# First iteration's row maxima by halves of the queries, memsets on GpSimd moved forward, last expert's products in another order

## The chip, the cores and the metric

The kernel runs on one core of one Trainium2 chip. The metric is device time in microseconds (us) for one execution of the whole program. The engines are called as the profile calls them: PE is TensorE, ACT is ScalarE, DVE is VectorE, POOL is GpSimd, SP is SyncE. SPq is SP's queue of DMA issues.

## What is computed

A layer norm without weights gives `xn` from x (2 batches, 1024 tokens, 128 features). Two branches take `xn` and are added to x. All is float32.

```python
def _L0_attn_ref(x, Wq, Wk, Wv, g_scale):      # 16 heads of 8, "cos" in the kernel
    q, k = _l2norm(q), _l2norm(k)
    scores = g_scale * jnp.einsum('bhqd,bhkd->bhqk', q, k)
    return jax.nn.softmax(scores, axis=-1) @ v

def _L0_ffn_ref(x, g1, g2, wq, wk, wv, wo, gate, w1, w2, w3):
    x = x + _attention(_rmsnorm(x, g1), wq, wk, wv, wo)   # rotary, causal, 16 query heads, 4 key heads
    x = x + _moe(_rmsnorm(x, g2), gate, w1, w2, w3)       # 4 experts, the best 2, hidden width 384
    return x
x = x + _L0_attn_ref(xn, ...) + _L0_ffn_ref(xn, ...)
```

## The kernel before

**Three stages.** The first normalises x, projects it and rounds the results into pairs of parts. The second runs both attentions. The third runs the experts. Each engine has its own hand-written program, and they meet at semaphores only.

**The attention loop.** There are 8 iterations (2 batches by 4 groups of 4 heads). An iteration has 52 score steps (`score_step`, line 1335): steps 0 to 31 are the cosine attention (two halves of the queries by 8 key tiles by two pairs of heads), steps 32 to 37 the causal attention of queries 0 to 511, steps 38 to 51 that of queries 512 to 1023. ACT takes the exponential of each step from PSUM (line 726), two pairs of banks being in use in turn, and PE multiplies the probabilities of a unit (both pairs of heads) with the values (`value_unit`, line 1354), two steps or more later.

**Row maxima.** Causal scores are shifted by the negated row maximum, which is carried as two extra rows of the transposed queries, `q_causal_t`. So before the causal steps of an iteration, its causal scores are computed a first time: 18 "max" jobs (`MAX_JOBS`), each of which fills two banks (line 1265) for DVE to reduce (line 891, or line 887 where the mask applies). Fills 4, 5 and 6 are the jobs of queries 0 to 511 and fills 0 to 3, 7 and 8 those of queries 512 to 1023. When the last job has been read, `shift_of_maxima` makes the two parts (lines 987 to 995), the "neg_max" job transposes them on PE (line 1298), DVE copies them to `neg_max_t` (line 974), and SP writes them with four DMAs into the rows of `q_causal_t` (line 471). PE waits for `neg_max_laid` at step 32.

**The order of jobs.** `jobs_of` gives each job a step. PE issues it right behind that step's scores (`fill_banks`), and DVE goes through the same list in the same order (`empty_banks`). All jobs share the banks 5, 6 and 7 in turn. Iterations 1 to 7 find 10 of their 18 max jobs done in the iteration before (`EARLY_STEPS`). Iteration 0 has all 18 of its own, at steps 6 to 27, and neg_max at step 29, besides the first ten of iteration 1 at 30 and later. "rope" and "cos" jobs transpose the next iteration's queries and keys, and "out" jobs the results.

**SP's order.** SP is one queue in program order. In iteration 0 it lays out the rope rows of iteration 1 (14 DMAs, line 420), waits for neg_max and writes the shifts (4 DMAs), and then lays out the cosine rows of iteration 1 (`lay_out_cos`, 20 DMAs, line 420) once its second "cos" job, at step 30, has been read.

**The way into the loop.** POOL clears the buffers and makes the constants at the start, rotates the rope inputs of four chunks (`rotate`, lines 549 to 556), and then clears the second pair of buffers: two memsets (`clear_rows(1)`), a cast that fills `q_cos_t[1]` (line 588) and a memset of `k_cos_t[1]` (line 590). DVE writes `xn` (line 825), and at the end of the stage the second parts (lines 875 and 869) of chunks 2 and 3. ACT waits for those before the exponentials of steps 2, 4 and 6, since the probabilities lie where the inputs of these parts were. PE runs `warm_up` products of 12 instructions at steps 2, 3 and 4.

**The end.** For each chunk of 512 tokens and each expert there are three blocks of hidden columns: `up` (lines 1425 and 1426), silu on ACT (line 775), the product on DVE (line 1201). `down` (line 1440) then makes 12 products, tile by tile, and `add_expert` (line 1189) adds four tiles into `x_tok`. The last chunk is stored by one DMA (line 480).

```python
if n % STEPS == COS_STEPS:
    pe.wait_ge(neg_max_laid, (it + 1) * LAID["neg_max"])
```

## Time and profile before

| | us |
|---|---|
| median of 3 runs | 668.68 (667.37 to 670.61) |
| the profiled execution | 668.55 |
| its span, first to last instruction | 666.8 |
| PE busy | 624.2 (94%) |
| ACT busy | 465.0 (70%) |
| DVE busy | 377.3 (57%) |
| POOL busy | 105.4 (16%) |
| PE's share of the chain that ended last | 77% |

The profile is of one execution. Its device time is 1.75 us more than its span. Busy times of PE are modelled, so a busy PE is not PE at its peak. The granted clock of PE was 0.995 of full speed over the span. The chain of waits follows the work back from the last instruction, at each step to what released it.

### The profile page before, as it was taken

The numbers are of one execution on the slowest core, as the hardware profiler recorded it, in microseconds if no ns is written. First come the engines' busy times: TensorE is split into PE (matmuls) and PEld (weight loads), VectorE is DVE, ScalarE is ACT, GpSimd is POOL, SyncE is SP. The second block draws the span as 40 slices with busy tenths as digits, with TensorE's granted clock in tenths as the row PEclk, the third lists the DMA queues.
The fourth block names the chain that finished last, engine by engine and source line by source line (L and its number), as shares of the span: only waits on it lengthen the run. The fifth ranks groups of instructions, "written<-read, shape, count | busy, mean of one in ns | idle before, by whom it ended". The sixth has DMA issues, their size and how long they took to land.

```text
span 666.8 us, 11655 instructions
## 1 busy us (share of the span) xinstructions
PE 624.2 (94%) x4222; PEld 289.9 (43%) x4222; DVE 377.3 (57%) x1094; ACT 465.0 (70%) x531; POOL 105.4 (16%) x257
## 2 busy tenths in 40 slices
PE   7878889999999999999999999999999899999996
PEld 6555333333333343333333333343333456565664
DVE  6897875564655556556555554655552366533433
ACT  1567768888898888889889888988988634422221
POOL 4584002102100310210021021022001310000000
PEclk9889999999999999999999999999999999999999
DMA  3002213113031220407222040221000000000000
GB/s 89 1 6 43 36 19 61 26 24 57 11 49 22 45 39 11 65 5 186 34 34 49 3 64 13 37 43 25 1 3 1 1 0 1 17 0 17 1 16 16
DMA packets 17527, 19.52 MB, mean 29 GB/s; under 512 B 6720, under 2 KB 14144, under 8 KB 17472
## 3 DMA queue, kind: packets, MB, share of 16 engines
q1 hardware_dynamic: 15072, 18.50, 15.6%
q8 instruction: 34, 0.56, 0.4%
q10 hardware_dynamic: 2400, 0.30, 0.3%
q14 instruction: 21, 0.17, 0.1%
HBM read 3.84 MB, written 1.05 MB: 7 GB/s over the span
## 4 chain that ended last, share of the span: by engine, by line
PE 77%; DVE 16%; issue 3%; ACT 2%; DMA 1%; SPq 0%; POOL 0%; DVEq 0%; ACTq 0%; POOLq 0%
PE ps L1354 28%; PE ps L1335 19%; PE ps L1440 7%; PE ps L1265 6%; PE ps L1425 5%; PE ps L1426 5%; PE ps L1302 3%; DVE neg_piece L891 3%; DVE masked_scores L887 3%; DVE out_t L1009 2%; PE ps L1288 1%; ACT probs L726 1%; PE ps L1284 1%; DVE probs L1201 1%; DVE xn L825 1%
## 5 line engine op out<-in xcount | busy, mean ns | idle before, releaser
L726 ACT ACTIVATE probs<-ps 128x1024 f32<-128x1024 f32 (+2 forms) x416 | 393.7, 991 | 73.9 <-PE ps L1335 68.3
L887 DVE CUSTOM_DVE_ANT_0 masked_scores<-ps,mask_q 128x384 bf16<-128x384 f32 (+3 forms) x256 | 111.6, 487 | 67.9 <-PE ps L1265 67.5
L1354 PE MATMUL ps<-probs,v_cos_pad 128*32 128x512 f32 x1024 | 136.4, 605 | 0.0
L1335 PE MATMUL ps<-q_cos_t,k_cos_t 64*128 64x512 f32 x512 | 121.2, 472 | 1.4 <-ACT probs L726 1.4
L601 POOL TENSOR_SCALAR_AFFINE_SELECT probs<-probs 128x512 f32<-128x512 f32 x64 | 40.5, 638 | 404.9 <-ACT probs L726 404.9
L1335 PEld LDWEIGHTS ps<-q_cos_t,k_cos_t 64*128 64x128 f32 x512 | 47.7, 184 | 116.8 <-ACT probs L726 75.1
L891 DVE TENSOR_REDUCE neg_piece<-ps 128x1 f32<-128x512 f32 x128 | 82.1, 684 | 20.0 <-PE ps L1265 20.0
L775 ACT ACTIVATE probs<-ps 128x512 f32<-128x512 f32 x48 | 28.5, 596 | 79.3 <-PE ps L1426 71.7
L1265 PE MATMUL ps<-k_causal_t,q_causal_t 33*128 33x512 f32 (+3 forms) x384 | 63.9, 370 | 18.5 <-DVE neg_piece L891 10.6
L1354 PE MATMUL ps<-probs,v_causal_pad 128*32 128x512 f32 (+3 forms) x768 | 78.5, 496 | 0.3 <-POOL probs L601 0.3
L1335 PE MATMUL ps<-q_causal_t,k_causal_t 64*128 64x512 f32 (+3 forms) x384 | 72.4, 404 | 3.9 <-ACT probs L726 2.3
L1201 DVE TENSOR_TENSOR probs<-probs,ps 128x512 f32<-128x512 f32 x48 | 32.9, 686 | 63.5 <-ACT probs L775 59.0
L1335 PEld LDWEIGHTS ps<-q_causal_t,k_causal_t 64*128 64x128 f32 x384 | 34.5, 184 | 76.9 <-issue 43.5
L1425 PE MATMUL ps<-probs,parts_cos 128*128 128x512 f32 x96 | 49.5, 598 | 0.2
L1265 PEld LDWEIGHTS ps<-k_causal_t,q_causal_t 33*128 33x128 f32 x384 | 34.9, 186 | 32.7 <-DVE neg_piece L891 18.4
L1440 PEld LDWEIGHTS ps<-parts_rope,probs 128*128 128x128 f32 x384 | 44.5, 192 | 10.6 <-DVE probs L1201 10.6
L1426 PE MATMUL ps<-probs,parts_cos 128*128 128x512 f32 x96 | 49.0, 592 | 0.0
L1440 PE MATMUL ps<-parts_rope,probs 128*128 128x128 f32 x384 | 45.9, 276 | 2.1 <-DVE probs L1201 2.0
L1009 DVE COPY out_t<-ps 128x512 f32<-128x512 f32 x32 | 22.1, 690 | 34.1 <-PE ps L1354 34.1
L1354 PEld LDWEIGHTS ps<-probs,v_cos_pad 128*32 128x32 f32 x1024 | 20.1, 108 | 34.2 <-issue 25.6
L907 DVE RECIPROCAL recip<-ps 128x16 f32<-128x16 f32 x32 | 8.2, 258 | 43.2 <-PE ps L1302 43.2
L1426 PEld LDWEIGHTS ps<-probs,parts_cos 128*128 128x128 f32 x96 | 18.2, 190 | 23.0 <-issue 23.0
(153 smaller groups left out, 468.6 us busy)
## 6 DMA issues: line engine op xcount, KB each, us to landing
q_causal_t<-parts_t_rope SPq DMA_DIRECT2D x64, 64.0 KB
q_cos_t<-parts_t_cos SPq DMA_DIRECT2D x56, 64.0 KB
k_cos_t<-parts_t_cos SPq DMA_DIRECT2D x28, 64.0 KB
k_cos_t<-parts_t_cos SPq DMA_DIRECT2D x56, 32.0 KB
parts_cos<-in_w SPq DMA_DIRECT2D x2, 768.0 KB, 5.5
x_tok<-in_x SPq DMA_DIRECT2D x4, 256.0 KB, 4.1
k_causal_t<-parts_t_rope SPq DMA_DIRECT2D x16, 64.0 KB
k_causal_t<-parts_t_rope SPq DMA_DIRECT2D x32, 32.0 KB
```

The lines of the kernel that those rows point to most:

```text
L601: pool.affine_select(out=triangle, in_=triangle, compare_op=ALU.is_ge, fill=0.0, base=0, pattern=[[0, GROUP], [1, P]], channel_multiplier= ...
L726: act.activation(step_probs(n), step_scores(n), ACT.Exp).then_inc(probs_ready, 1)
L887: ins = dve.tensor_tensor_reduce(out=masked_scores[:, head % 2, at:at + keys], in0=scores, in1=mask_q[:, BANK - keys:BANK], scale=-1.0, sc ...
L891: ins = dve.tensor_reduce(to, scores, AX.X, ALU.max, negate=True)
L1009: dve.tensor_copy(out_t[:, half * BANK:(half + 1) * BANK], acc).then_inc(sums_copied, 1)
L1201: dve.tensor_tensor(hidden[e % 2][:, h, :], gated[k % 2], ps[:, 2 + k % 2, :], ALU.mult)\
L1265: ins = pe.matmul(aux(m + i)[:, at - keys:at], rounded(q_causal_t[it % 2][rows, pair, t * P:(t + 1) * P]), rounded(k_causal_t[it % 2][rows ...
L1335: ins = pe.matmul(slot(n)[:, i, at:at + width], rounded(keys[:, j * P:(j + 1) * P]), rounded(queries[:, q0:q0 + width]), start=True, stop= ...
L1354: ins = pe.matmul(acc[32 * h:32 * h + 32, lo:], v, unit_probs(n)[:, h, lo:], start=j == 0, stop=True, skip_group_check=True)
L1425: pe.matmul(ps[:, k % 2, :], w_1[:, e, h * P:(h + 1) * P], tokens, start=True, stop=True)
L1426: pe.matmul(ps[:, 2 + k % 2, :], w_3[:, e, h * P:(h + 1) * P], tokens, start=True, stop=True)\
L1440: ins = pe.matmul(ps[:, 4 + e % 2, t * DIM:(t + 1) * DIM], hidden[e % 2][:, h, t * P:(t + 1) * P], w_2[:, e * HT + h, :], start=h == 0, st ...
```

## The change

- `FIRST_MAX_STEPS`: in iteration 0 the six max jobs of queries 0 to 511 come first (steps 6 to 14) and their shift is made, transposed at step 17 and written. The other twelve go to steps 16 to 33, and their shift is transposed at step 35.
- The shifts of iteration 0 are written by 8 DMAs for each half, one row of 512 queries each, where 4 DMAs wrote all. SP's order in iteration 0 is then: rope rows of iteration 1, shifts of half 0, cosine rows of iteration 1, shifts of half 1.
- PE waits at step 32 for the first 8 of these DMAs and at step 38 for all 16.
- The early jobs of iteration 1 go to steps 36 to 51 (`FIRST_EARLY_STEPS`). The rope jobs move from 12 and 15 to 13 and 15, the cos jobs from 28 and 30 to 27 and 30.
- `warm_up` runs at step 2 only.
- POOL: `clear_rows(1)` and the memset of `k_cos_t[1]` go to the start of the program, ahead of `choose`. The cast into `q_cos_t[1]` waits until DVE has written the second parts of all four chunks.
- The last expert of the last chunk (`last_down`) takes its 12 products block by block of hidden columns instead of tile by tile, into four banks. The first two blocks need the hidden product next to last only. DVE adds each tile as it is done, and two DMAs of two tiles store them.

```diff
-FIRST_MAX_STEPS = (6, 7, 8, 10, 11, 13, 14, 16, 17, 18, 19, 20, 21, 22, 23, 25, 26, 27)
...
+FIRST_MAX_JOBS = (tuple(n for n, (pair, fill) in enumerate(MAX_JOBS) if fill in (4, 5, 6)),
+                  tuple(n for n, (pair, fill) in enumerate(MAX_JOBS) if fill not in (4, 5, 6)))
+FIRST_MAX_STEPS = ((6, 8, 9, 11, 12, 14), (16, 18, 19, 21, 22, 24, 25, 26, 28, 29, 31, 33))
+FIRST_EARLY_STEPS = (36, 38, 40, 42, 43, 45, 46, 48, 49, 51)
+HALF_1_STEP = COS_STEPS + 6
...
-        out += [(step, 0, ("max", 0, n)) for n, step in enumerate(FIRST_MAX_STEPS)]
-        out += [(24, 0, ("out", 0, 0)), (29, 0, ("neg_max", 0, 0)), (12, 0, ("rope", 1, 0)), (15, 0, ("rope", 1, 1))]
-        out += [(step, 0, ("cos", 1, n)) for n, step in enumerate((28, 30))]
+        for half in range(2):
+            out += [(step, 0, ("max", 0, n)) for n, step in zip(FIRST_MAX_JOBS[half], FIRST_MAX_STEPS[half])]
+        out += [(17, 0, ("neg_max", 0, 0)), (35, 0, ("neg_max", 0, 1)), (24, 0, ("out", 0, 0))]
+        out += [(13, 0, ("rope", 1, 0)), (15, 0, ("rope", 1, 1)), (27, 0, ("cos", 1, 0)), (30, 0, ("cos", 1, 1))]
...
-        out += [(step, 0, ("max", it + 1, n)) for n, step in enumerate(EARLY_STEPS)]
+        out += [(step, 0, ("max", it + 1, n)) for n, step in enumerate(EARLY_STEPS if it else FIRST_EARLY_STEPS)]
...
+    return it + 2
...
-LAID = {"cos": 16 * 5 * GROUP, "rope": 16 * (2 * GROUP + 6), "neg_max": 16 * GROUP}
+LAID = {"cos": 16 * 5 * GROUP, "rope": 16 * (2 * GROUP + 6), "neg_max": 16 * GROUP, "first_neg_max": 16 * 2 * GROUP}
...
+    return min(shifts, 2) * LAID["first_neg_max"] + max(shifts - 2, 0) * LAID["neg_max"]
...
+        last_banks = (5, 6, 7, 0)
...
+            def lay_out_first_shifts(half):
+                sp.wait_ge(aux_read, fills_through("neg_max", 0, half))
+                for h in range(GROUP):
+                    for s in range(HALVES):
+                        row = (h % 2) * HEAD_ROWS + SHIFT_ROW + s
+                        first = 2 * SEQ_TILES * h + SEQ_TILES * s + CT * half
+                        sp.dma_start(q_causal_t[0][row:row + 1, h // 2, half * BANK:(half + 1) * BANK],
+                                     neg_max_t[first:first + CT, :]).then_inc(neg_max_laid, 16)
...
+                if it == 0:
+                    lay_out_first_shifts(0)
+                    lay_out_cos(1)
+                    lay_out_first_shifts(1)
+                    continue
                 sp.wait_ge(aux_read, fills_through("neg_max", it, 0))
                 for h in range(GROUP):
                     row = (h % 2) * HEAD_ROWS + SHIFT_ROW
...
-            for c in range(CHUNKS):
+            for c in range(CHUNKS - 1):
...
+            for t in range(TILES - CT, TILES, 2):
+                b, t0 = divmod(t, SEQ_TILES)
+                dst = out[b, t0 * P:(t0 + 2) * P, :].rearrange("(t p) d -> p t d", p=P)
+                sp.wait_ge(experts_done["last_tiles_summed"], t + 2 - (TILES - CT))
+                sp.dma_start(dst, x_tok[:, t * DIM:(t + 2) * DIM].rearrange("p (t d) -> p t d", t=2))\
+                  .then_inc(experts_done["stored"], 16)
+            sp.wait_ge(experts_done["stored"], 16 * (CHUNKS + 1))
...
             clear_rows(0)
+            clear_rows(1)
+            pool.memset(k_cos_t[1][:, :, :], 1.0).then_inc(rows_cleared, 1)
             pool.memset(choose[:, :, :], 0.0).then_inc(choices_made, 1)
...
-            clear_rows(1)
+            pool.wait_ge(cos_halves, CHUNKS)
+            pool.wait_ge(rope_halves, CHUNKS)
             pool.wait_ge(cos_shift_steps, 9)
             pool.tensor_copy(rounded(q_cos_t[1][:, :, :]), rest_of_q[:, :].unsqueeze(2).to_broadcast([P, 2, SEQ]))\
                 .then_inc(rows_cleared, 1)
-            pool.memset(k_cos_t[1][:, :, :], 1.0).then_inc(rows_cleared, 1)
...
-                    if it >= 1:
-                        dve.wait_ge(neg_max_laid, it * LAID["neg_max"])
+                    shifts = shifts_of(it) - 1 if it else a
...
                     dve.wait_ge(aux_filled, m + 1)
                     dve.tensor_copy(neg_max_t[:, :], aux(m)[0:2 * GROUP * SEQ_TILES, 0:P]).then_inc(aux_read, 1)
...
-                    if a == len(MAX_JOBS) - 1:
-                        shift_of_maxima(m + 2, it)
+                    if it == 0 and a in (FIRST_MAX_JOBS[0][-1], FIRST_MAX_JOBS[1][-1]):
+                        half = a == FIRST_MAX_JOBS[1][-1]
+                        shift_of_maxima(m + 2, half + 0, slice(half * CT, (half + 1) * CT))
+                    elif a == len(MAX_JOBS) - 1:
+                        shift_of_maxima(m + 2, it + 1, slice(0, SEQ_TILES))
...
-            def shift_of_maxima(read, it):
+            def shift_of_maxima(read, shifts, tiles):
                 dve.wait_ge(aux_read, read)
-                dve.tensor_tensor(neg_max[:, :, :], neg_piece[:, :, :, 0], neg_piece[:, :, :, 1],
+                dve.tensor_tensor(neg_max[:, :, tiles], neg_piece[:, :, tiles, 0], neg_piece[:, :, tiles, 1],
                                   ALU.min).then_inc(neg_max_steps, 1)
...
-                dve.wait_ge(neg_max_steps, it * 3 + 1)
-                if it:
-                    dve.wait_ge(aux_filled, fills_through("neg_max", it - 1, 0))
-                dve.tensor_copy(rounded(halves[:, 0]), neg_max[:, :, :]).then_inc(neg_max_steps, 1)
...
+                dve.wait_ge(neg_max_steps, shifts * 3 + 1)
+                if shifts:
+                    dve.wait_ge(aux_filled, fills_through("neg_max", max(shifts - 2, 0), 1 if shifts == 2 else 0))
+                dve.tensor_copy(rounded(halves[:, 0, :, tiles]), neg_max[:, :, tiles]).then_inc(neg_max_steps, 1)
...
-                dve.wait_ge(experts_done["down_products"], c * EXPERTS + (e + 3))
+                last = (c, e) == (CHUNKS - 1, EXPERTS - 1)
+                if not last:
+                    dve.wait_ge(experts_done["down_products"], c * EXPERTS + (e + 3))
...
+                    if last:
+                        dve.wait_ge(experts_done["last_tiles"], t + 1)
+                    bank = last_banks[t] if last else 4 + e % 2
                     ins = dve.scalar_tensor_tensor(
-                        out=acc_t, in0=ps[:, 4 + e % 2, t * DIM:(t + 1) * DIM], scalar=comb[:, at:at + 1], in1=acc_t,
+                        out=acc_t, in0=ps[:, bank, t * DIM:(t + 1) * DIM], scalar=comb[:, at:at + 1], in1=acc_t,
                         op0=ALU.mult, op1=ALU.add)
-                ins.then_inc(experts_done["outputs_summed"], 1)
+                    if last:
+                        ins.then_inc(experts_done["last_tiles_summed"], 1)
+                if not last:
+                    ins.then_inc(experts_done["outputs_summed"], 1)
...
-                    if a == 0:
+                    if a == (0 if it else FIRST_MAX_JOBS[0][0]):
...
-                    pe.wait_ge(neg_max_steps, it * 3 + 3)
+                    pe.wait_ge(neg_max_steps, 3 * (shifts_of(it) if it else a + 1))
...
                 if n == 2:
                     pe.wait_ge(other_rows_copied, 4)
-                if 2 <= n <= 4:
                     warm_up(WARM_UP, 5)
                 if n % STEPS == COS_STEPS:
-                    pe.wait_ge(neg_max_laid, (it + 1) * LAID["neg_max"])
+                    pe.wait_ge(neg_max_laid, neg_max_through(shifts_of(it) if it else 1))
+                if n == HALF_1_STEP:
+                    pe.wait_ge(neg_max_laid, neg_max_through(2))
...
+            def last_down():
+                c, e = CHUNKS - 1, EXPERTS - 1
+                pe.wait_ge(experts_done["outputs_summed"], c * EXPERTS + (e + 1))
+                for h in range(HT):
+                    pe.wait_ge(experts_done["hidden"], c * (EXPERTS * HT) + (e * HT + max(h, 1) + 3))
+                    for t in range(CT):
+                        ins = pe.matmul(ps[:, last_banks[t], t * DIM:(t + 1) * DIM],
+                                        hidden[e % 2][:, h, t * P:(t + 1) * P], w_2[:, e * HT + h, :],
+                                        start=h == 0, stop=h == HT - 1, skip_group_check=True)
+                        if h == HT - 1:
+                            ins.then_inc(experts_done["last_tiles"], 1)
...
                 if c < CHUNKS - 1:
                     up(c + 1, 0)
-                down(c, EXPERTS - 1)
+                    down(c, EXPERTS - 1)
+            last_down()
```

## Rows read from the trace of the kernel before

**Rows 1.** Windows: us, busy PE, PEld, DVE, ACT, POOL (instructions), clock, DMA, GB/s.

```profile
62.19:96.38 34.19, 29.63 (x215) 11.33 (x211) 28.03 (x90) 23.80 (x25) 0.00 (x0) 1.00 0.15 24
```

**Rows 2.** Timeline of PE (start, length, instructions): steps 6, 30, 32, 38, 52.

```profile
62.19 0.50 PE L1335 MATMUL ps<-q_cos_t,k_cos_t 64*128 64x512 f32 x2
...
96.38 0.50 PE L1335 MATMUL ps<-q_cos_t,k_cos_t 64*128 64x512 f32 x2
...
99.88 0.50 PE L1335 MATMUL ps<-q_causal_t,k_causal_t 64*128 64x512 f32 x2 [0.75 <-DMA q_causal_t<-neg_max_t]
...
105.88 0.50 PE L1335 MATMUL ps<-q_causal_t,k_causal_t 64*128 64x512 f32 x2
...
121.27 0.39 PE L1335 MATMUL ps<-q_cos_t,k_cos_t 64*128 64x512 f32 x2
```

**Rows 3.** Waits of PE, 60 to 96.5 us: total, times, longest.

```profile
PE ps L1265 <- DVE neg_piece L887: 3.1, 4, 1.0
PE ps L1265 <- DVE neg_piece L891: 1.5, 3, 0.6
```

**Rows 4.** Groups by form, 60 to 100 us: busy us, mean ns, idle before.

```profile
L891 DVE TENSOR_REDUCE neg_piece<-ps 128x1 f32<-128x512 f32 x18 | 11.6, 685 | 3.8 <-PE ps L1265 3.8
...
L1265 PE MATMUL ps<-k_causal_t,q_causal_t 33*128 33x512 f32 x26 | 5.6, 427 | 1.6 <-DVE neg_piece L891 0.9 <-DVE neg_piece L887 0.7
```

**Rows 5.** Timeline of SPq: first and last issues of the cosine rows.

```profile
98.60 1.94 SPq L420 DMA_DIRECT2D k_cos_t<-parts_t_cos  x3
...
110.26 1.17 SPq L420 DMA_DIRECT2D q_cos_t<-parts_t_cos  x2
```

**Rows 6.** Line 471: ns min/median/max of its 32 issues.

```profile
L471 SPq DMA_DIRECT2D q_causal_t<-neg_max_t x32: 610/628/698, 95.8 to 496.5; - x32
```

**Rows 7.** Chain of waits: landing of the last shift DMA.

```profile
97.88 1.95 DMA q_causal_t<-neg_max_t
```

**Rows 8.** Timeline of POOL: `choose`, and beside the first score steps.

```profile
6.59 0.57 POOL L512 MEMSET choose<- 128x512 f32 x1
...
53.49 2.60 POOL L588 CAST q_cos_t<-rest_of_q 128x2048 fp32r<-128x2048 f32 x1
56.04 1.81 POOL L590 MEMSET k_cos_t<- 128x2048 f32 x1
```

**Rows 9.** Timeline of DVE beside the first score steps.

```profile
54.26 2.91 DVE L875 TENSOR_TENSOR parts_cos<-probs,parts_cos 128x1024 fp32r<-128x1024 f32 x1
57.09 0.81 DVE L869 TENSOR_TENSOR parts_rope<-probs,parts_rope 128x640 fp32r<-128x640 f32 x1
59.21 1.23 DVE L875 TENSOR_TENSOR parts_cos<-probs,parts_cos 128x1024 fp32r<-128x1024 f32 x1 [1.30 <-ACT parts_cos L672]
```

**Rows 10.** Timeline of ACT: the exponential of step 2.

```profile
57.21 1.03 ACT L726 ACTIVATE probs<-ps 128x1024 f32<-128x1024 f32 x1 [2.20 <-DVE parts_cos L875]
```

**Rows 11.** Timeline of DVE: `xn` of chunk 0 and of chunk 3.

```profile
9.25 1.11 DVE L825 TENSOR_SCALAR xn<-x_tok,s_mean,scales 128x128 f32<-128x128 f32 x4
...
21.19 2.91 DVE L825 TENSOR_SCALAR xn<-x_tok,s_mean,scales 128x128 f32<-128x128 f32 x4
```

**Rows 12.** Timeline of PE: the same eight products twice.

```profile
12.85 2.96 PE L1236 MATMUL ps<-w_qk,probs 128*128 128x416 f32 x8
...
28.70 4.76 PE L1236 MATMUL ps<-w_qk,probs 128*128 128x416 f32 x8 [2.10 <-DVE probs L836]
```

**Rows 13.** Windows, inside the second group of products.

```profile
30.00:31.50 1.50, 1.50 (x3) 0.68 (x2) 1.50 (x2) 0.31 (x1) 1.50 (x2) 0.50 0.00 0
```

**Rows 14.** Timeline, end of the program, DVE and PE.

```profile
659.25 0.69 DVE L1201 TENSOR_TENSOR probs<-probs,ps 128x512 f32<-128x512 f32 x1 [1.03 <-ACT probs L775]
659.86 1.12 DVE L1189 SCALAR_TENSOR_TENSOR x_tok<-ps,comb,x_tok 128x128 f32<-128x128 f32 x4
...
659.99 2.94 PE L1440 MATMUL ps<-parts_rope,probs 128*128 128x128 f32 x24 [1.41 <-DVE probs L1201]
...
662.98 1.13 DVE L1189 SCALAR_TENSOR_TENSOR x_tok<-ps,comb,x_tok 128x128 f32<-128x128 f32 x4 [2.00 <-PE ps L1440]
```

## What the change was predicted to do

> **What bounds the kernel now.** I read the window over the stretch in question first. Between step 6 and step 30 of iteration 0, 34.19 us, PE is busy 29.63, DVE 28.03 and ACT 23.80 [rows 1]. Nothing there is full, and both PE and DVE are close, so the question is who waits for whom. The timeline of PE gives the boundaries: step 6 at 62.19, step 30 at 96.38, step 32 (first causal step) at 99.88, step 38 (first of the second half of the queries) at 105.88, and step 52, where iteration 1 begins, at 121.27 [rows 2]. The waits of PE name the loss: max fills waited for DVE to read the banks, 3.1 us behind line 887 and 1.5 us behind line 891, 4.6 us in all [rows 3]. Step 32 carries a wait for the shift DMAs too [rows 2], though a short one. Last I read SP's queue. It is busy for 12.8 us with the 20 DMAs of iteration 1's cosine rows, from 98.60 to 110.26 + 1.17 = 111.43, but nobody waits behind them before the change [rows 5]. After it, someone does.
>
> **The way into the loop.** POOL's cast into `q_cos_t[1]` starts at 53.49 and takes 2.60 [rows 8]. DVE's second part of chunk 2 started beside it and took 2.91, the same instruction for chunk 3 took 1.23 [rows 9], and ACT's exponential of step 2 starts at 57.21 on exactly its end [rows 10]. With the cast held until all second parts are written, 2.91 - 1.23 = 1.7 us go. ACT's next pieces (step 2, two first parts, steps 3 to 5) are then back to back, so nothing else is late there: step 6 moves by **-1.7**. Bounds are 0 and -1.7. The cast itself now runs beside DVE's first row maxima. I count nothing for it, as those read PSUM and DVE is not yet late; at worst the first jobs lose its 2.6 us [rows 8], which the spread jobs behind absorb in part.
>
> The memsets that move forward (two of `clear_rows(1)`, one of `k_cos_t[1]`, 1.81 us for the last [rows 8]) now stand ahead of `choose`, whose memset began at 6.59 [rows 8]. They take 1.81 x 2.5 = 4.5 us by their sizes, so POOL is in them until about 11.1. `choose` is ready that much later, near 13.5, and PE reads it after 46 us: no cost. But DVE writes `xn` of chunk 0 from 9.25, four instructions in 1.11 us, and the four of chunk 3, beside POOL's tensor products, took 2.91 us: 1.8 us lost to POOL [rows 11]. No row shows this instruction beside a memset. Bounds: 0 (line 869 ran in 0.81 beside the memset of `k_cos_t` [rows 8, 9]) and +1.8. I take **+1.8**, since the row with the same instruction is the nearer one, and all that follows up to the loop hangs on `xn` of chunk 0. The Trainium skill has a rule for both rows ("SBUF — State Buffer", section "Who interferes with whom"): a DVE instruction with two SBUF inputs contends only with a POOL instruction that reads SBUF, but a copy, cast or `tensor_scalar` in a two-port mode contends with any, and whoever comes second waits for the whole instruction. The trace agrees for the product beside a memset (0.81 us, free) and for the `tensor_scalar` beside a product (2.91 against 1.11); no run here shows the `tensor_scalar` beside a memset. By that rule the moved memsets cost the 1.8, and they undo the gain of the cast.
>
> The 24 warm-up products of steps 3 and 4 go. PE waited for ACT there, so they save nothing. They were PE's only work in part of that stretch, and without them PE is silent between step 4, which goes when the exponential of step 2 is done, near 57, and step 5, which goes when that of step 3 is, near 59. After such a silence, 2.10 us long, the clock fell once: eight products took 2.96 us at 12.85 and 4.76 us at 28.70 [rows 12], and inside the second group the granted clock was 0.50, the lower level of 1.2 GHz [rows 13]. So 0 or +1.8; I take 0, because ACT has the longer chain there, and leave it to the range.
>
> **Step 6 to step 30.** Eighteen max jobs before step 28 become 16 before step 30. A job's two products are 0.43 us busy each and overlap each other and their neighbours [rows 4], so about 0.3 of PE a job: two less are -0.6. Of the 4.6 us of waits for DVE [rows 3] I expect 3.6 to go: the spacing goes from 1.2 to 1.5 steps a job, some 1.9 us, against 2 x 0.685 = 1.37 of DVE a job [rows 4]. DVE still has 28.03 - 2 x 1.37 = 25.3 us of work in 30 us, so local waits of 1 us stay. The extra shift (three small instructions, a transpose and a copy) hides beside them. Sum **-4.2**, bounds -0.6 and -5.2. Step 30 comes at 96.38 - 1.7 + 1.8 - 4.2 = 92.3.
>
> **Step 32 and its wait.** By then steps take 1.25 us. The neg_max job at 17 is read near 77, SP has been in the 14 rope DMAs since about 75.2 and leaves them near 84.2 (14 x 0.64), and 8 shift DMAs later, at 0.63 each [rows 6], it is 89.3; they have landed by 91. Step 32 comes near 95, so this is hidden by about 4 us. Without this cover it would cost what is missing, one for one.
>
> **Step 38 is the new wait.** The 8 DMAs of the second shifts stand in SP's queue behind `lay_out_cos(1)`, which cannot start before the cos job at step 30 is read. From step 30 to the first of its issues took 98.60 - 96.38 = 2.2 us [rows 2, 5]; the 20 issues take 12.8 [rows 5]; the eighth shift DMA is issued 7 x 0.63 = 4.4 later [rows 6]; landing takes 1.95 from there [rows 7]. Sum: 92.3 + 2.2 + 12.8 + 4.4 + 2.0 = 113.7. Without it PE would be at step 38 after the 105.88 - 96.38 = 9.5 us of before, less the wait of 0.75 at step 32 and one max job, so near 92.3 + 8.5 = 100.8 [rows 2]. Hence it stands about **13 us**, and everything behind step 38 on PE (scores, early max jobs, value products) stands with it; ACT and DVE run dry. Step 38 moves by 113.7 - 105.88 = **+7.8**. No row shows the issue of so small a DMA (one row from four pieces of 512 bytes): the two shortest here take 1.17 / 2 = 0.58 [rows 5], the longest of line 471 takes 0.70 [rows 6], and since the new ones are a quarter of those of line 471 I let the lower end go to half of their time, 0.31. That is 2.2 us less or 0.5 more. What is gained before step 30 is already in the 92.3, and nothing gained between steps 30 and 38 can help, as SP's queue alone sets step 38.
>
> **Step 38 to step 52** took 15.39 [rows 2]. Nine early jobs instead of six stand in it: 3 x 0.3 = **+0.9** [rows 4]. PE starts after a silence of 13 us, longer than those after which the clock fell; I price the slow restart with the pair in [rows 12], **+1.8**, bounds 0 and 1.8. Iteration 1 has the same jobs as before, and its rows were laid out by 108, so the delay passes on whole.
>
> **The end.** The last hidden product is done at 659.25 + 0.69; the 12 products take 2.94 from 659.99; four adds follow, 1.13 from 662.98, to 664.1, and the store behind them [rows 14]. After the change eight of the products (2.94 x 8 / 12 = 2.0) can run from about 658.6, when the last `up` leaves PE. The four of the last block follow in 1.0, near 660.6 to 661.5. DVE is then the bound: adds of expert 2 from 659.86 for 1.12 [rows 14], the four last ones until about 662.1. That is 664.1 - 662.1 = **-2.0**. The second store is issued then and takes as long as the one before. Bounds: 0 and -2.9, the whole of the products.
>
> **Sum** against the profiled execution of 668.55: +7.8 + 0.9 + 1.8 - 2.0 = +8.5, so **677.1 us**. That execution stands 0.13 below the median, which I leave out.
>
> **Rivals.**
> - *The memsets don't hold `xn`.* Speaks for it: line 869 beside a memset [rows 8, 9]. All else as above: 677.1 - 1.8 = 675.3.
> - *The stretch stays dear*: DVE's 25 us, in a row with three banks, leave 3 us more of waits than I think, or the clock falls before step 6 (+1.8 [rows 12]). Either gives 679 to 682.
> - *The other side: no stall at step 38.* The issues can begin 2.2 us after step 30 and must end 2 us before step 38, 8.5 us after step 30. If the 28 passed in these 4.3 us, at 0.15 us an issue, step 38 would be met near 100.8 and the clock would hold: 100.8 - 105.88 = -5.1, + 0.9 - 2.0 = -6.2, so 662.3. It decides before that: the sum is nothing when step 38 comes at 105.2, with 8.7 us for the 28, or 0.31 an issue. Against it stands 12.8 / 20 = 0.64 an issue, for the same DMAs [rows 5], and 0.63 for the shifts [rows 6]. If only some of the terms are at their good ends (stretch at -5.2, no hold, issues of 0.31, no slow clock, -2.9 at the end), the time is 677.1 - 1.0 - 1.8 - 2.2 - 1.8 - 0.9 = 669.4, which counts as no change.
> - *The halves don't do what they say*, step 38 being met and step 32 late instead: needs the first shifts 4 us later than worked out; it would shift SP's whole queue, and the end is the same stall, later. I fold it into the dear case.
>
> **How the numbers follow.** Forecast 0.50, memsets free 0.27, dear stretch or clock 0.12, most terms good 0.07, no stall 0.04. The range reaches from the memset case with a little more gained (677.1 - 1.8 - 2.8 = 672.5) to the dear case (681). A measurement of this kernel can tell about 0.5%, 3.3 us, from no change: above 672.0 counts as slower, below 665.3 as faster. Slower 0.90, within 0.07, faster 0.03.
>
> **What would show it.** In the profile after: PE's longest wait in the loop is at line 1335 for the DMA into `q_causal_t`, 12 to 14 us, at step 38, ending near 114; ACT is idle as long; the granted clock falls behind it. SP issues 20 line-420 DMAs and at once 8 shift DMAs. The waits of line 1265 on DVE fall from 4.6 to about 1. DVE's line 875 takes 1.2 both times, and line 825 of chunk 0 takes about 2.9 or starts late; if it takes 1.11, the first rival holds. At the end the two stores are issued 2 us earlier against the last silu. The prediction is wrong if PE passes step 38 without a wait of several us: then SP's order is not what I read.

## The result, and the profile after

| | before | after |
|---|---|---|
| median, us | 668.58 of 4 runs (667.37 to 670.61) | 680.06 of 4 runs (678.66 to 683.0) |
| ratio after / before | | 1.0171 (95% interval 1.0133 to 1.0208) |
| the profiled execution, us | 668.55 | 678.66 |
| its span, us | 666.8 | 676.9 |
| granted clock over the span | 0.995 | 0.985 |

The change makes the kernel slower by 11.5 us of median, and the interval of the ratio lies wholly above 1. The page of the profile after, its busy line and two of its lines by 40 slices (each digit a tenth, 16.9 us a slice), shows at once that this is no new work:

```profile
PE 621.9 (92%) x4199; PEld 287.8 (43%) x4199; DVE 378.5 (56%) x1098; ACT 465.0 (69%) x531; POOL 105.3 (16%) x257
...
PE   6868982999999999999999999999999899999998
...
PEclk9999996999999999999999999999999999999999
```

PE has 2.3 us less to do than before (624.2), DVE 1.2 more, ACT the same, and still the span is 10.1 longer. One slice stands out, the seventh (101.5 to 118.4 us): PE is busy for two tenths of it, and the clock in it is 0.6. In the timeline of PE (start, length, instructions, and in brackets the idle time before them and who ended it) the lines that answer to [rows 2] are these, steps 6, 30, 32 and 38, and the start of iteration 1:

```profile
64.23 0.49 PE L1395 MATMUL ps<-q_cos_t,k_cos_t 64*128 64x512 f32 x2
...
94.65 0.49 PE L1395 MATMUL ps<-q_cos_t,k_cos_t 64*128 64x512 f32 x2
...
97.33 0.73 PE L1395 MATMUL ps<-q_causal_t,k_causal_t 64*128 64x512 f32 x4
...
116.04 0.79 PE L1395 MATMUL ps<-q_causal_t,k_causal_t 64*128 64x512 f32 x2 [12.17 <-DMA q_causal_t<-neg_max_t]
...
133.98 0.39 PE L1395 MATMUL ps<-q_cos_t,k_cos_t 64*128 64x512 f32 x2
```

Step 38 follows a silence of 12.17 us that a DMA into `q_causal_t` ended. The DMA queue of SP in that stretch tells what that DMA stood behind:

```profile
86.50 4.99 SPq L487 DMA_DIRECT2D q_causal_t<-neg_max_t  x8
96.56 1.94 SPq L442 DMA_DIRECT2D k_cos_t<-parts_t_cos  x3
...
108.24 1.17 SPq L442 DMA_DIRECT2D q_cos_t<-parts_t_cos  x2
109.45 5.39 SPq L487 DMA_DIRECT2D q_causal_t<-neg_max_t  x8
```

From 96.56 SP issues the 20 cosine rows without a gap until 109.4, then at once the 8 shift DMAs. The chain of waits passes through the same place: by line, for 90 to 120 us, and its last pieces before step 38.

```profile
by line: SPq L442 40.1%; SPq L487 13.7%; PE ps L1414 11.4%; PE ps L1395 9.3%; issue 6.0%; DMA q_causal_t<-neg_max_t 5.8%; PE ps L1324 5.8%; PE ps L1343 4.0%; DVE parts_t_cos L1003 2.3%; DVE masked_scores L933 2.3%; DVE neg_piece L933 0.3%; 
...
96.56 0.56 SPq L442
...
109.45 0.64 SPq L487
...
113.26 0.57 SPq L487
113.84 0.42 issue
114.25 1.75 DMA q_causal_t<-neg_max_t
```

From 96.56 to 114.25, for 17.7 us, the chain is SP's issuing. Before the change nobody waited for the 20 cosine rows, and only the issues of the four shift DMAs, from 95.80 to 97.84, were on the chain.

With the boundaries of [rows 2] and those above, the 10.1 us are split as follows. "Predicted" is the working ahead of the result.

| stretch | before | after | difference | predicted |
|---|---|---|---|---|
| start to step 0 of the loop | 51.72 | 55.74 | +4.0 | +1.8 |
| step 0 to step 6 | 10.47 | 8.49 | -2.0 | -1.7 |
| step 6 to step 30 | 34.19 | 30.42 | -3.8 | -4.2 |
| step 30 to step 38 | 9.50 | 21.39 | +11.9 | +11.9 |
| step 38 to iteration 1 | 15.39 | 17.94 | +2.5 | +2.7 |
| iteration 1 to the last hidden product | 538.67 | 538.50 | -0.2 | 0 |
| from there to the end of the span | 6.86 | 4.42 | -2.4 | -2.0 |

**The first row** is the one that differs. In the timeline of DVE after the change the four `xn` of chunk 0 take the 1.11 us of [rows 11], but they start at 11.28 and not at 9.25, because two small instructions ahead of them were held:

```profile
6.78 1.65 DVE L856 TENSOR_SCALAR s_mean<-s_mean 128x8 f32<-128x8 f32 x1
6.87 1.58 DVE L858 TENSOR_SCALAR roots<-s_var 128x8 f32<-128x8 f32 x1
...
11.28 1.11 DVE L871 TENSOR_SCALAR xn<-x_tok,s_mean,scales 128x128 f32<-128x128 f32 x4
```

POOL's timeline has the first moved memset under them, from 6.60 to 8.41:

```profile
6.60 1.81 POOL L551 MEMSET q_causal_t<- 128x2048 f32 x1
```

The next two memsets keep POOL busy until 11.1. On PE the wait for the first `xn` is longer for that, and the first projection then takes 4.52 us where it took 2.96 [rows 12], at a granted clock of 0.50, the level of 1.2 GHz. Timeline of PE, and a window inside these eight products (us, busy PE, PEld, DVE, ACT, POOL, clock, DMA, GB/s):

```profile
12.45 0.66 PE L1285 MATMUL ps<-ident,xn 128*128 128x128 f32 x4 [2.06 <-DVE xn L871]
14.43 0.83 PE L1285 MATMUL ps<-ident,xn 128*128 128x128 f32 x4 [1.32 <-DVE xn L871]
15.04 4.52 PE L1295 MATMUL ps<-w_qk,probs 128*128 128x416 f32 x8
```
```profile
15.00:16.50 1.50, 1.50 (x5) 0.79 (x4) 1.43 (x9) 0.60 (x1) 0.00 (x0) 0.50 0.00 0
```

So of the +4.0, 2.0 are the later `xn`, and 4.52 - 2.96 = 1.6 the clock. The last 0.4 is the clock too: the eight transposes of the rope inputs just ahead of the loop take 1.90 us and took 1.47. And not all of the 2.0 is the hold. Line 856 starts at 6.78, where its counterpart before started at 6.45, and with the memsets back at their old place (a_late_memsets, below) it starts at 6.81. So 0.3 us have nothing to do with the memsets, and the hold is 1.7.

**Steps 0 to 6.** DVE's second parts of chunks 2 and 3 both take 1.2 us now, at 58.00 and 61.26, and POOL's cast starts at 63.34, behind them. **Steps 6 to 30.** The waits of PE for DVE, 4.6 us in [rows 3], are 2.3 from 64 to 94.6:

```profile
PE ps L1324 <- DVE neg_piece L933: 1.4, 2, 0.7
PE ps L1324 <- DVE neg_piece L937: 0.9, 2, 0.6
```

**Behind step 38** the granted clock is still that of the silence, 0.50 or 1.2 GHz, and from 121 us it is full again. Windows of after:

```profile
110.00:115.00 5.00, 0.00 (x0) 0.00 (x0) 0.00 (x0) 0.00 (x0) 0.00 (x0) 0.50 0.09 16
115.00:119.00 4.00, 2.96 (x14) 1.07 (x16) 1.29 (x2) 1.02 (x1) 0.00 (x0) 0.50 0.01 3
...
121.00:125.00 4.00, 3.43 (x34) 1.34 (x28) 3.78 (x7) 3.26 (x4) 0.00 (x0) 1.00 0.00 0
```

**The end**, answering to [rows 14]: all 24 products of the last two experts are through by 673.8, the adds follow tile by tile, and the first of the two stores is issued 0.5 us before the last add is done.

```profile
670.96 2.86 PE L1513 MATMUL ps<-parts_rope,probs 128*128 128x128 f32 x24
672.39 2.28 DVE L1245 SCALAR_TENSOR_TENSOR x_tok<-ps,comb,x_tok 128x128 f32<-128x128 f32 x8
674.19 0.89 SPq L523 DMA_DIRECT2D out_dram<-x_tok  x2
```

### The profile page after: what moved, and what is told of

Read it like the earlier page. It is cut to its first block, busy times and chain, and to the rows that moved or that the text cites. A ratio compares the mean times of both kernels' runs of the same rounds, so it can differ in the third digit from the quotient of the medians.

```text
span 676.9 us, 11630 instructions
## 1 busy us (share of the span) xinstructions
PE 621.9 (92%) x4199; PEld 287.8 (43%) x4199; DVE 378.5 (56%) x1098; ACT 465.0 (69%) x531; POOL 105.3 (16%) x257
## 4 chain that ended last, share of the span: by engine, by line
PE 77%; DVE 14%; SPq 2%; ACT 2%; issue 2%; DMA 1%; POOL 0%; DVEq 0%; ACTq 0%; POOLq 0%
PE ps L1414 28%; PE ps L1395 19%; PE ps L1500 6%; PE ps L1324 6%; PE ps L1485 5%; PE ps L1486 5%; PE ps L1361 2%; DVE neg_piece L937 2%; DVE masked_scores L933 2%; DVE out_t L1060 2%; SPq L442 2%; PE ps L1347 1%; ACT probs L772 1%; PE ps L1343 1%; DVE probs L1260 1%
## 5 line engine op out<-in xcount | busy, mean ns | idle before, releaser
L1395 PE MATMUL ps<-q_causal_t,k_causal_t 64*128 64x512 f32 (+3 forms) x384 | 72.9, 408 | 16.0 <-DMA q_causal_t<-neg_max_t 12.2
L1500 PEld LDWEIGHTS ps<-parts_rope,probs 128*128 128x128 f32 x360 | 41.7, 192 | 8.3 <-DVE probs L1260 8.3
L1500 PE MATMUL ps<-parts_rope,probs 128*128 128x128 f32 x360 | 42.9, 276 | 0.7 <-DVE probs L1260 0.6
```

The source lines that it names most:

```text
L1395: ins = pe.matmul(slot(n)[:, i, at:at + width], rounded(keys[:, j * P:(j + 1) * P]), rounded(queries[:, q0:q0 + width]), start=True, stop= ...
L1500: ins = pe.matmul(ps[:, 4 + e % 2, t * DIM:(t + 1) * DIM], hidden[e % 2][:, h, t * P:(t + 1) * P], w_2[:, e * HT + h, :], start=h == 0, st ...
```

## The experiments

The theory: the order in SP's queue makes the stall at step 38 and with it the loss, the moved memsets cost at the start, and three small gains are real: the later cast, the wider spacing of the max jobs ("the spread") and the new end. Its rivals: something else delays step 38 or the start, or the gains are only moved. In the diffs the unchanged line is the context. The ratios are against the kernel before, run beside each kernel on the same chip: its medians there were 670.61, 669.8 and 668.76 in the three groups of runs. Medians of one kernel differ by up to 2 us between groups, so a difference of one or two us is read from the stretches of a profile and not from medians.

### One line of SP's order swapped (a_swap)

The kernel after the change, with the shifts of half 1 ahead of the cosine rows:

```diff
                     lay_out_first_shifts(0)
-                    lay_out_cos(1)
                     lay_out_first_shifts(1)
+                    lay_out_cos(1)
```

> The changed kernel with one edit in SP's order of iteration 0: the shifts of half 1 go ahead of iteration 1's cosine rows. Theory (step 38 waits because 20 DMAs of about 0.64 us stand ahead of the 8 shift DMAs): the shifts are issued as soon as neg_max of half 1 is read, near 101.6 us on the changed kernel's clock, the last of them 4.8 us later, landed near 108.2. Step 38 moves from 116.0 to about 108.2 (-7.8), a wait of about 4 us stays in front of it, and the cosine rows land near 122, ahead of step 52 near 125, so nothing new is late. Span 676.9 - 7.8 = 669.1, up to 1.3 us less if the clock no longer falls at step 38; about 670 us. Rival A (the wait is the price of the halves themselves, or of landing under the traffic of the rows): step 38 stays within 2 us of 116. Rival B (the cosine rows, now later, are waited for at step 52 instead): step 38 improves, but step 52 carries a wait on cos rows of several us and the total gains under 3 us.

Measured: 672.31 us (671.12 to 673.09, 10 runs), ratio 1.0038 (1.0017 to 1.0059). One line gives back 7.8 us of the 11.5. PE at step 38, and the queue of SP:

```profile
109.87 0.79 PE L1395 MATMUL ps<-q_causal_t,k_causal_t 64*128 64x512 f32 x2 [3.78 <-DMA q_causal_t<-neg_max_t]
```
```profile
88.47 20.31 SPq L487 DMA_DIRECT2D q_causal_t<-neg_max_t  x16
108.88 1.95 SPq L442 DMA_DIRECT2D k_cos_t<-parts_t_cos  x3
```

Step 30 to step 38 is 13.0 us (21.4 before the swap), and nobody waits for the cosine rows, which are now issued from 108.88 on. The 3.78 us that stay are the path of half 1 itself: its neg_max is made only at step 35, and 8 issues and a landing follow. So 8.4 us of the stall of 12.2 were the order of the queue, and 3.8 are the late neg_max of half 1.

### The memsets back at their old place (a_late_memsets)

```diff
             clear_rows(0)
-            clear_rows(1)
-            pool.memset(k_cos_t[1][:, :, :], 1.0).then_inc(rows_cleared, 1)
...
                 rotate(c)
+            clear_rows(1)
+            pool.memset(k_cos_t[1][:, :, :], 1.0).then_inc(rows_cleared, 1)
```

> The changed kernel with the three memsets put back behind the rotation of the last chunk, all else as changed (the cast still waits for the second parts). Theory (the memsets at the start hold DVE's tensor_scalar instructions for 2.0 us, and the longer silence of PE lets its clock fall in the first projection, another 1.7 us): the loop's first score step comes back from 55.7 to about 51.7 us, DVE's line 856 takes 0.2 again instead of 1.65, the eight products of the first projection take 2.96 instead of 4.52. All that follows is shifted by -4.0: about 674.7 us. Rival (the delay at the start is of another origin, such as x landing 0.24 us later in this profile, or it is made good before the loop): the loop starts within 1 us of 55.7.

Measured: 677.67 us (676.15 to 680.8, 4 runs), ratio 1.0111 (1.0065 to 1.0157). `xn` starts at 9.76, line 856 takes 0.32, and step 0 comes at 54.16 where 55.74 was. That is 1.6 us, not the 4.0 that the theory wanted, for the clock fell in the first projection all the same, where PE had waited less than in the kernel after:

```profile
10.93 0.66 PE L1285 MATMUL ps<-ident,xn 128*128 128x128 f32 x4 [1.21 <-DVE xn L871]
12.87 0.66 PE L1285 MATMUL ps<-ident,xn 128*128 128x128 f32 x4 [1.29 <-DVE xn L871]
13.36 4.65 PE L1295 MATMUL ps<-w_qk,probs 128*128 128x416 f32 x8
```

The hold is the memsets' work: `xn` starts 1.5 us earlier without it. The fallen clock need not be: it comes in one execution and stays away in another of nearly the same shape.

### More warm-up products before the first projection (a_warm32)

```diff
-EARLY_WARM_UP, BETWEEN_CHUNKS, WARM_UP = 23, 8, 6
+EARLY_WARM_UP, BETWEEN_CHUNKS, WARM_UP = 32, 8, 6
```

> The changed kernel with 32 instead of 23 warm-up products at PE's start (9 x 0.24 = 2.2 us more), which fills the silence of 2.06 us that the held xn left. This parts the 3.8 us between 9.25 and the first read of the projections (17.99 before, 21.75 after) into hold and clock. Theory (2.0 us hold, the rest a fallen clock): the granted clock stays at full speed over the first projection, its eight products take 2.96 instead of 4.52, the loop starts about 1.6 us earlier than 55.7, near 54.1; xn of chunk 0 still begins at 11.3. Rival (the clock fell for the second silence, between the transposes at 13 to 14.4 us, or the products were slow for another reason): the eight products still take 4.5.

Measured: 676.67 us (676.22 and 677.12, 2 runs), ratio 1.0104 (1.0046 to 1.0162). `xn` starts at 11.26 as in the kernel after. PE's silence ahead of the first transposes is 1.26 us instead of 2.06, and the projection is at full clock:

```profile
12.43 0.65 PE L1285 MATMUL ps<-ident,xn 128*128 128x128 f32 x4 [1.26 <-DVE xn L871]
14.90 2.96 PE L1295 MATMUL ps<-w_qk,probs 128*128 128x416 f32 x8
```

Step 0 comes at 53.15, 2.6 us earlier. The two terms of the +4.0 are separate: here the hold is whole and the clock's part is gone, and more than gone, since the granted clock is full from 47.5 to 53 us too, where the kernel before had 0.76 from 45 to 52. But with a_late_memsets beside it (1.21 us of silence, fallen; 1.26 here, not fallen) one execution cannot show that the extra products kept the clock. The median of two runs, 3.4 us better, speaks for it. Against it stand the kernels best and best_warm3 (below), which are the same up to the loop, both with 26 products: in best the eight products take 2.96 behind a silence of 1.10, in best_warm3 the clock fell behind a shorter one.

```profile
10.94 0.66 PE L1285 MATMUL ps<-ident,xn 128*128 128x128 f32 x4 [0.60 <-DVE xn L871]
...
13.44 4.58 PE L1295 MATMUL ps<-w_qk,probs 128*128 128x416 f32 x8
```

All profiles together say more of what the moved memsets cost. With the memsets behind the rotation (before, a_late_memsets, b_cast, b_end, best, best_warm3, b_cast_end_warm3) the eight products are slow in five of seven profiles (4.08 to 4.65 us), and step 0 comes at 53.2 on average (51.72 to 54.20). With the memsets at the start (after, a_swap, a_warm32, a_warm_steps, b_memsets) they are slow in four of five (4.11 to 4.88), and step 0 comes at 54.8 (53.15 to 56.10). The difference is 1.7 us, the size of the hold. The fallen clock comes with either order, and the profiled execution of the kernel before is one of the two of seven that were spared.

### The warm-up products of steps 3 and 4 back (a_warm_steps)

```diff
                     pe.wait_ge(other_rows_copied, 4)
+                if 2 <= n <= 4:
                     warm_up(WARM_UP, 5)
```

> The changed kernel with the warm-up products of steps 3 and 4 put back. In two of five profiles without them (the two edited kernels whose step 5 to step 6 took 2.5 us) the granted clock fell between 60 and 70 us, in the changed kernel's own profile it did not. Theory (without the products PE is silent for 1.8 us before step 5, and the clock falls there in some executions, worth 1.2 us to step 6): the clock is 1.00 from 55 to 97 us, step 5 to step 6 takes 1.4 us, and the median is 0.5 to 1 us below the changed kernel's 680. Rival (the products cost or gain nothing, the clock falls with or without them): no difference in the median, and low clock between 60 and 70 us may still show.

Measured: 681.3 us (678.9 to 682.77, 4 runs), ratio 1.0163 (1.0115 to 1.0211): no gain. Step 0 to step 6 takes 9.40 us, where the kernel after takes 8.49. The clock is 1.00 there, and the 24 products stand in PE's way instead, since ACT no longer comes late: it waits 1.15 us for the scores behind them. Of the four profiles without these products, two have a granted clock of 0.83 from 60 to 70 us (a_swap, a_late_memsets) and two have 1.00 (after, a_warm32).

### The memsets alone (b_memsets)

The kernel before with its two `clear_rows(1)` memsets and that of `k_cos_t[1]` ahead of `choose`, the cast where it was:

```diff
             clear_rows(0)
+            clear_rows(1)
+            pool.memset(k_cos_t[1][:, :, :], 1.0).then_inc(rows_cleared, 1)
             pool.memset(choose[:, :, :], 0.0).then_inc(choices_made, 1)
```

> The kernel before with the memsets alone moved to the start, nothing else changed. The cast then follows the rotation at once, some 2.7 us earlier against DVE than before. Theory (memsets cost 2.0 hold and 1.7 clock; the cast, earlier, holds a short DVE instruction and the second part of chunk 2 runs free): xn of chunk 0 begins at about 11.3, the loop starts about 4.0 later, at 55.7, and step 6 about 2.5 later than 62.19, near 64.9; about 671 us, slower. Rival (memsets on POOL don't hold DVE; it was a drift of the profile): loop starts at 51.7, total about 667, as the second part of chunk 2 now runs free.

Measured: 670.89 us (670.28 to 676.28, 10 runs), ratio 1.0028 (1.0003 to 1.0054). The hold is there as in the kernel after:

```profile
6.64 1.78 DVE L810 TENSOR_SCALAR s_mean<-s_mean 128x8 f32<-128x8 f32 x1
...
11.26 1.11 DVE L825 TENSOR_SCALAR xn<-x_tok,s_mean,scales 128x128 f32<-128x128 f32 x4
```

Step 0 comes at 54.53 and step 6 at 63.95 (62.19 before). The loop starts 2.8 us late and not the 4.0 of the theory; the eight products take 4.11 here. The memsets' move also takes the cast out of the way of DVE's second part of chunk 2: the cast follows the rotation at 54.31, holds a short instruction instead (line 858, 0.87 us), and line 875 takes 1.22. Step 0 to step 6 is 9.42, and part of what the memsets cost comes back in it.

### The memsets behind `choose` (b_memsets_behind_choose)

The same three memsets, behind `choose` instead of ahead of it, so that they meet `xn` itself. This measures the row that the prediction had not:

```diff
                     pool.tensor_copy(rounded(to), of).then_inc(choices_made, 1)
+            clear_rows(1)
+            pool.memset(k_cos_t[1][:, :, :], 1.0).then_inc(rows_cleared, 1)
```

> The kernel before with the three memsets placed behind choose, at about 8.9 to 13.4 us, POOL's idle stretch in the profile of before. This puts a memset beside line 825 itself, as the prediction had it. Theory (a tensor_scalar of DVE on SBUF is held by any instruction of POOL, a memset too): the tiny ones at 6.5 us are free, line 825 of chunk 0 takes 2.5 to 3 us instead of 1.11 or is cut by holds of up to 1.8 us each, PE's first transposes come 1.5 to 3 us later, chunk 1 is held too; loop start 2 to 5 us late. Rival (only the very small operations of 8 columns were held, by another cause): line 825 takes 1.1 twice and the loop starts as before.

Measured: 672.89 us (671.9 to 677.97, 8 runs), ratio 1.0059 (1.0031 to 1.0086). DVE, and POOL beside it:

```profile
9.75 4.40 DVE L825 TENSOR_SCALAR xn<-x_tok,s_mean,scales 128x128 f32<-128x128 f32 x4
```
```profile
9.06 1.81 POOL L508 MEMSET q_causal_t<- 128x2048 f32 x1
10.80 0.96 POOL L509 MEMSET k_causal_t<- 128x1024 f32 x1
11.69 1.81 POOL L533 MEMSET k_cos_t<- 128x2048 f32 x1
```

The four instructions, 1.11 us before, take 4.40. The first alone takes 3.83, from 9.75 to 13.58, and the last memset ends at 13.50: it was held through all three memsets. That is 3.3 us more, nearly twice the term of the sum. Step 0 comes at 56.09 (51.72 before). The prediction had set beside this step the rule of the Trainium skill's "SBUF — State Buffer", section "Who interferes with whom": a `tensor_scalar` in a two-port mode contends with any POOL instruction, and the one that comes second is blocked for the whole of the other. This trace and that of the kernel after agree (3.83, 1.65 and 1.58 us), and here the hold goes beyond the one instruction that was under way.

### The cast alone (b_cast)

```diff
+            pool.memset(k_cos_t[1][:, :, :], 1.0).then_inc(rows_cleared, 1)
+            pool.wait_ge(cos_halves, CHUNKS)
+            pool.wait_ge(rope_halves, CHUNKS)
             pool.wait_ge(cos_shift_steps, 9)
```

> The kernel before with one edit: POOL's cast into the second query buffer comes last and waits until DVE has written the second parts of all four chunks; the memsets stay behind the rotation. Theory: DVE's second part of chunk 2 (line 875) takes 1.22 instead of 2.91, step 6 comes 1.7 us earlier against step 0 than the 10.47 us before, so 8.8; total -1.7, ratio 0.9975. Rival (another piece, such as ACT's write of the first parts or the landing of the rope rows, is late next): step 0 to step 6 stays above 10.

Measured: 669.34 us (667.27 to 673.65, 10 runs), ratio 0.9994 (0.9965 to 1.0022). Both second parts take 1.22 us, yet step 0 to step 6 is 9.38 us (10.47 before) and not the 8.8 of the theory. The timeline of PE says why, and that of ACT who pays (its last line waits for PE):

```profile
58.53 1.06 PE L1356 MATMUL ps<-probs,v_cos_pad 128*32 128x512 f32 x8
59.53 1.60 PE L1220 MATMUL ps<-ident 128*128 128x128 f32 x12
61.06 0.73 PE L1337 MATMUL ps<-q_cos_t,k_cos_t 64*128 64x512 f32 x4
```
```profile
62.01 2.86 ACT L728 ACTIVATE probs<-ps 128x1024 f32<-128x1024 f32 x3 [0.99 <-PE ps L1337]
```

The 12 warm-up products, free while ACT was late, now stand between PE and the scores. So 1.1 us come of the cast alone in this stretch, and the removal of the warm-ups carries the rest of the 2.0. In the whole time the 1.1 does not show: the interval of the ratio includes 1, and the fastest runs of both kernels take 667.27. In the profiled execution it is lost again at once, for the granted clock is 0.66 from 80 to 90 us, and step 6 to step 32 takes 40.5 us (37.7 before).

### The end alone (b_end)

The kernel before with `last_down`, its adds by tile and the two stores of the change.

```diff
-                down(c, EXPERTS - 1)
+                    down(c, EXPERTS - 1)
+            last_down()
```

> The kernel before with the last expert's products by blocks of hidden columns and the two stores, nothing else. Theory: from the end of the last hidden product to the end of the span 4.4 us instead of 6.86 (2.0 from DVE's adds, 0.4 from the half-sized last store), total -2.4, ratio 0.9964. Rival (the gain needs the later phase of the changed kernel, or the products in four banks are slower): over 6 us.

Measured: 666.33 us (665.0 to 669.04, 10 runs), ratio 0.9951 (0.9926 to 0.9977). The span ends 665.7 - 661.21 = 4.5 us behind the last hidden product, 6.86 before: 2.4 us. The ratio agrees within its interval (1.5 to 5.0 us).

### All at their best place (best)

The kernel after, with what the runs above suggest: SP's order swapped, the jobs of half 1 packed to steps 16 to 30 and its neg_max at 32, the cos jobs behind it, memsets late, warm-ups of steps 3 and 4 back, 26 early warm-up products.

```diff
-FIRST_MAX_STEPS = ((6, 8, 9, 11, 12, 14), (16, 18, 19, 21, 22, 24, 25, 26, 28, 29, 31, 33))
+FIRST_MAX_STEPS = ((6, 8, 9, 11, 12, 14), (16, 18, 19, 20, 22, 23, 24, 26, 27, 28, 29, 30))
...
-        out += [(17, 0, ("neg_max", 0, 0)), (35, 0, ("neg_max", 0, 1)), (24, 0, ("out", 0, 0))]
-        out += [(13, 0, ("rope", 1, 0)), (15, 0, ("rope", 1, 1)), (27, 0, ("cos", 1, 0)), (30, 0, ("cos", 1, 1))]
+        out += [(17, 0, ("neg_max", 0, 0)), (32, 0, ("neg_max", 0, 1)), (24, 0, ("out", 0, 0))]
+        out += [(13, 0, ("rope", 1, 0)), (15, 0, ("rope", 1, 1)), (33, 0, ("cos", 1, 0)), (34, 0, ("cos", 1, 1))]
```

> The changed kernel with: shifts of half 1 ahead of the cosine rows on SP; the twelve max jobs of half 1 at steps 16 to 30 instead of 16 to 33, neg_max of half 1 at 32 instead of 35, the two cos jobs at 33 and 34; the memsets back behind the rotation; the warm-up products of steps 3 and 4 back, and 26 instead of 23 at PE's start. Theory: step 38 waits 12.2 us in the changed kernel because of the queue (3.8 left with the order swapped) and needs about 7 us from the reading of neg_max; three steps earlier leave 0 to 1.5 us. Span: 666.8 - 2.0 (cast) - 2.4 (end) - 3.5 (spread) + 0 to 1.5 (step 38) + 1.0 (more jobs behind it) = about 661 us, time about 662.5, ratio 0.988 to 0.993. Rival (DVE becomes the bound between steps 16 and 30, 12 jobs in 15 steps): the waits of PE on the max reads come back, up to 3 us, and the time is 665 to 667.

Measured: 666.88 us (665.38 to 668.13, 12 runs), ratio 0.995 (0.9926 to 0.9975). Faster than before, but by no more than b_end gives alone, and not the 662.5 of the theory; the time is the rival's. The stall is gone:

```profile
103.64 0.50 PE L1396 MATMUL ps<-q_causal_t,k_causal_t 64*128 64x512 f32 x2 [0.35 <-DMA q_causal_t<-neg_max_t]
```

Step 6 (61.68) to step 38 is 41.96 us, 43.69 before: 1.7 gained. But step 38 to iteration 1 (120.12) is 16.48, 15.39 before: 1.1 lost again. Windows from step 6 to iteration 1, of before and of this kernel:

```profile
62.19:121.27 59.08, 52.54 (x389) 20.61 (x387) 42.58 (x121) 43.25 (x47) 6.25 (x23) 1.00 0.20 33
```
```profile
61.68:120.12 58.44, 52.44 (x386) 20.73 (x388) 43.48 (x125) 43.59 (x47) 6.61 (x24) 1.00 0.21 33
```

PE's work is the same 52.5 us. What was gained in front was work put behind, and PE is short of time there too; only 0.6 us is really saved. PE still waits 2.8 and 1.5 us for DVE's reads in this stretch (2.6 and 3.1 before), since the jobs stand nearly as close together as before.

### Half of the warm-up products (best_warm3, b_cast_end_warm3)

In both, 6 of the 12 warm-up products stay at each of steps 3 and 4. The first is `best` with that alone, the second the kernel before with the cast last and the new end.

```diff
                 if 2 <= n <= 4:
-                    warm_up(WARM_UP, 5)
+                    warm_up(WARM_UP if n == 2 else 3, 5)
```

> The combined kernel (order on SP swapped, half 1 earlier, memsets late, last expert by blocks) with 3 instead of 6 warm-up products at steps 3 and 4. Theory: 0.9 us less than with six, ratio about 0.9935, so the halves give nothing over the kernel with the cast, the end and 3 products alone, because the max jobs moved out of the stretch before step 32 are done behind it. Rival (the halves are worth something of their own, since step 6 to step 52 took 58.4 instead of 59.1): ratio 1 us below that of the other kernel, 0.992.

> The kernel before with the cast last, the last expert by blocks, and 3 instead of 6 warm-up products at steps 3 and 4. With all six, step 0 to step 6 took 9.4 us in every profile with a free second part; without any it took 8.5 to 8.7, or 9.8 where the clock fell. Theory (six products stand in the way of step 4 and 5's scores once the second part is free, three fit in the wait for ACT and still hold the clock): step 0 to step 6 takes 8.5 to 8.7, clock 1.00 from 55 to 70; total -1.9 - 2.4 = -4.3 against before, ratio 0.9935. Rival (three products are too few for the clock): it falls between 60 and 70 in the profile or the spread of the runs grows, and the ratio is 0.995 or above, like the end alone.

Measured: best_warm3 664.39 us (664.23 to 666.85, 6 runs), ratio 0.9922 (0.9896 to 0.9947), the fastest kernel of the study: 0.8% below before, and by the medians 2.3% below the changed one. Step 0 to step 6 is 8.52 us (9.37 in best). At the same granted clock of 0.995 best takes 665.4 to 665.6 and best_warm3 664.2 to 664.5, so the half of the products is worth 1.1 us, near the 0.9 expected, and the rest of the 2.5 between the medians is the clock. b_cast_end_warm3 669.9 us (665.16 to 670.96, 12 runs), ratio 0.9998 (0.9978 to 1.0018), though it has the same gain to step 6 (8.65) and the same end. Windows of the two from 80 to 90 us, first the one without the halves, then best_warm3:

```profile
80.00:90.00 10.00, 8.59 (x48) 2.75 (x44) 6.34 (x29) 4.15 (x5) 0.00 (x0) 0.66 0.35 55
```
```profile
80.00:90.00 10.00, 8.90 (x62) 3.07 (x62) 6.90 (x13) 6.60 (x8) 0.00 (x0) 1.00 0.36 58
```

In the first the clock fell to 0.66 in mid-loop, where 18 jobs stand close together and PE waits for DVE, and step 6 to step 32 takes 40.6 us (37.7 before). Most of its runs have a granted clock of 0.987 and take 669.9, one has 0.997 and takes 665.16, no less than the fastest of b_end (665.0). The same fall stands in the profile of b_cast, the other kernel with the late cast and the old order of jobs, and in no profile with the old order and the early cast or with the new order. What the spread of the jobs buys may be this rather than its 0.6 us of waits. No run changes the spread alone with all else as in best_warm3, so that reason is argued, not shown.

## Why the prediction was right, point by point

Predicted 677.1 (672.5 to 681.0); 678.66 in the profiled execution, 680.06 in the median.

- **The stall at step 38: right in mechanism, place and size.** Step 30 to step 38 was put at 2.2 + 12.8 + 4.4 + 2.0 = 21.4 us and took 21.39. Its terms: 1.9 from step 30 to the first issue (94.65 to 96.56), 12.9 for the 20 cosine rows (until 109.45), 4.4 for seven shift DMAs (until 113.83), 2.2 until the eighth has landed. The one open term, the small DMAs, came out on the value taken: 0.63 from issue to issue, for a quarter of the bytes. The wait itself was 12.2 where about 13 was said. Step 38 came at 116.04 and not 113.7 only because step 30 came 2.35 later. a_swap showed that 8.4 us of the wait are the order alone.
- **What stands behind step 38: right.** +2.5 for +2.7 (jobs and fallen clock together). In best, with the same nine early jobs and the clock held, the stretch takes 16.48 us, so the jobs are about 1.1 (0.9 predicted) and the clock about 1.5 (1.8 predicted).
- **Steps 6 to 30: right,** -3.8 for -4.2, with 2.3 us of waits for DVE left where 1 was expected. It counts in full here only because step 38 hangs on SP's queue, which starts from step 30: the jobs that were moved behind step 30 are done while PE stands still. In `best`, without the stall over it, a slightly denser re-ordering is worth 0.6 us to iteration 1, since the jobs come back behind.
- **The cast: right in size by luck, wrong in what carries it.** -2.0 for -1.7. Two errors cancel: b_cast gives 1.1 alone, and the removed warm-ups, put at nothing, the rest. The term "warm-ups removed: 0" is the step that failed here: in b_cast ACT waits 0.99 us for PE behind the 12 products. The term was worth about -0.9 with the clock held, and its other bound is real too: in a_late_memsets the clock from 60 to 70 us was 0.83.
- **The start of the loop: the mis-sized term.** +1.8 was predicted, +4.0 measured. The mechanism of the hold is right, but its place is not: I looked at `xn`, four large instructions, and the memsets held two of 8 elements ahead of it. That it came to 1.7 all the same is luck, for beside `xn` itself the memsets cost 3.3. The 2.2 us that are missing are mostly PE's clock, 1.6 in the first projection and 0.4 just ahead of the loop, and 0.3 stand ahead of the held instructions. By the twelve profiles above, the fallen clock is not shown to come of the change: it falls in the first projection with either place of the memsets, and the one profile of before that was the base did not have it. The prediction let the clock fall at steps 4 to 5 and not here. Its price for a fall was also read from a place where a fall is free: in [rows 12] the group at 28.70 is 1.8 us slow, as the prediction says, but the group behind it then waits 0.69 us for DVE, where after the change the group at 32.29 takes 3.06 and the next waits 2.39. In the first projection and behind step 38 nothing takes up the loss. The rival "memsets don't hold `xn`" fell with b_memsets and b_memsets_behind_choose.
- **The end: right.** -2.4 for -2.0, alone and in place. From the last hidden product to the last add it is -2.0 (4.17 and 2.19 us); the other 0.4 is the last store, half as large, which the prediction took to be as long as the one before.
- **The sum** is 1.6 us low against the profiled execution, nearly all of it the start. The median is 1.4 above that execution. The clock over the span was 0.985 in that one, and 0.979, 0.972 and 0.979 in the others.
- **The other rivals.** No stall at step 38 would have needed issues of 0.15 us; they took 0.63. Step 32 was not late: it came at 97.33 without a wait.

Two points stay open: what decides whether the clock falls in the first projection (it fell behind a silence of 0.60 us and held behind one of 1.26), and how much of best_warm3's gain is the spread's effect on the clock.

## What to carry to other kernels

SP's queue issues in program order, and each issue cost 0.5 to 0.7 us here: put the DMAs in the order in which they are needed, not in that in which their code was written. One swapped line was worth 7.8 us here, more than the cast (1.1 in its own stretch, none in the whole time), the spread (0.6) and the end (2.4) together. Where the bound engine's work is only moved from in front of a point to behind it, count it in both stretches; and an idle stretch of another engine is only free if nothing short stands beside it on which a long chain hangs. And a term read against one profile takes over that profile's luck with the clock: look at several before a difference of 2 us is put down to the change.

## What the runs showed of the hardware that was not expected

- Two `tensor_scalar` of 128x8 elements took 1.65 and 1.58 us beside a POOL memset of 1.81, against 0.32 for the first of them without it. Four of 128x128 took 4.40 beside three memsets, against 1.11; the first of them was held for 3.83 us, through all three.
- A shift DMA of a quarter of the bytes takes SP's queue nearly as long as the one it replaces: a median of 0.57 us an issue (0.57 to 0.64), against 0.63 (0.61 to 0.70) in [rows 6].
- The granted clock falls in one execution and not in the next with the same program up to that point, and in the first projection it fell behind silences of 0.6 to 5.1 us and held behind 1.1 to 1.3. The time goes with it: the 29 runs of the kernel before beside the second group take 667.3 to 668.4 us at a granted clock of 0.997 over the span, 668.5 to 670.9 at 0.994 and 0.995, 670.4 to 672.4 at 0.990 to 0.992, and 676.2 at 0.982.
- A fallen clock costs only where PE's work is on the chain: the projection at 28.70 in [rows 12] was 1.8 us slow for nothing.
